# Attention on one core: the products of probabilities and values are issued in two bursts per group of heads in place of four single ones

## The chip, the cores and the metric

The kernel is one program on one NeuronCore of a Trainium2 chip. The time is device microseconds (us) of that core for one launch, as the median of several runs; the profiled execution is one such run, taken with the hardware profiler. TensorE is called PE here, its weight loads PEld, VectorE is DVE, ScalarE is ACT, GpSimd is POOL and the queue that issues the transfers is SP.

## What is computed

The input is four sequences of 512 tokens with 128 features. Six layers follow one another, each on layer-normed tokens with a residual sum: a mixture of 16 experts with half weight (stage `f0` in the kernel), causal attention with 16 heads of 8 features (`at`), the same mixture again (`f1`), a second mixture of 8 experts with a fixed capacity (`m0`), a gated linear recurrence (`rg`), and that second mixture again (`m1`). The change touches the attention alone:

```python
q = _proj_heads(in_features, q_proj_weight, h)
k = _proj_heads(in_features, k_proj_weight, h)
v = _proj_heads(in_features, v_proj_weight, h)
mask = jnp.triu(jnp.full((s, s), MASK_VAL, dtype=q.dtype), k=1)[None, None]
scores = jnp.einsum('bhqd,bhkd->bhqk', q, k) / sqrt(d_k) + mask
attn = jax.nn.softmax(scores, axis=-1)
out = jnp.einsum('bhqk,bhkd->bhqd', attn, v)
out = out.transpose(0, 2, 1, 3).reshape(b, s, -1)
return jnp.einsum('bsv,mv->bsm', out, o_proj_weight)
```

## The kernel before

Attention goes by groups of four heads: 4 sequences times 4 groups of heads make 16 groups. A sequence of 512 tokens is four blocks of 128. The causal mask leaves 10 of the 16 pairs of a query block and a key block, so a group has 10 units (`UN`), and the stage has 160 (`NU`).

Each unit is computed twice. In the first pass, `P1` (line 1255) writes the scores of one query block against one key block for four heads, 512 columns, into a PSUM bank; on the diagonal a second matmul adds the mask (line 1258). DVE reduces each such bank to its row maxima (`max_unit`, line 886, tile `tile_max`). After ten units DVE joins the maxima (line 891), PE transposes them (`M`, line 1236), ACT copies them to `mrow` (line 666), and a transfer puts them as an additional row under the queries. In the second pass, `P2` (line 1271) writes the transposed scores, with the maximum already taken off by that row, ACT takes the exponential into `pt` (`exp_unit`, line 633; key blocks 0 and 1 lie in `arena_f`, 2 and 3 in `pt_b`), and on a diagonal unit POOL clears the half above the diagonal (`diagonal`, line 532).

The units of the second pass are ordered by key block: 4 units for key block 0, 3 for block 1, 2 for block 2, 1 for block 3. `K_LAST` holds the index of the last one of each key block, which is [3, 6, 8, 9]; `K_DIAG` that of the first, [0, 4, 7, 9]. When a key block is complete, `PV` (line 1286) multiplies it with the values: four matmuls, one per head, each on its own strip of 32 columns of the array (`tile_position=(0, 32 h)`), 512, 384, 256 or 128 columns wide for key block 0, 1, 2 or 3. All four key blocks of a group add up in one PSUM bank, `YB`. Then ACT copies the bank to `ots` (`sums`, line 697), PE transposes it (`OT`, line 1294), and DVE divides by the sum of the probabilities, which is one of the columns (lines 938 and 940). The operands are float32, and each of the four matmuls shows in the trace as two, so that a `PV` is 8 weight loads and 8 matmuls.

The order of PE's instructions is written out by the loop that fills `plan_pe`. Stage `at` is 180 steps long (`STEPS`, that is 160 plus `V_LAG` = 20). Step i takes, in this order: `P1` of unit i; what `side` holds for the step (norms, transposes, projections, `M` and `OT`); `P2` of unit i - 17 (`P_LAG`); and `PV`, if unit i - 20 is the last of a key block. The other engines walk through the same steps in their own loops. In a group these are the steps whose number ends in 3, 6, 8 and 9: the `PV` of key block 0, 1, 2 and 3. `M` and `OT` of a group lie in a step that ends in 2. From step 160 on there is no `P1` any more.

The two passes share a ring of six PSUM banks (`slots`, `SL`). While both run, a `P1` waits until the maxima of the `P1` three steps earlier have been taken, and a `P2` until the exponentials three steps earlier are done. A `PV` waits for `exp_done` of the last unit of its key block and for `tri_done` of POOL; that of key block 0 also waits until `YB` of the group before has been copied. ACT waits, before it writes the diagonal unit of a key block into `pt`, until the `PV` of the same key block of the group before has been done (`pv_done`).

Of the kernel before, what the change touches and what calls it, by code (L numbers as in the profile page):

```python
# [15 lines left out]
TB = S // P  # L16
# [34 lines left out]
K_LAST = [K_UNITS.index((k, TB - 1)) for k in range(TB)]  # L51
# [4 lines left out]
def build(nc, x_in, wup, wdn, proj, w1, w2, vecs, bias0, b2, consts, out):  # L56
    ctx = ExitStack()
    with ctx:
# [165 lines left out]
        P_LAG, V_LAG = 17, 20  # L224
# [24 lines left out]
        for i in range(-40, NU + V_LAG + 20):  # L249
            for name, every, shift, count in (("S", UN * HG, -34, B), ("A", UN * HG, -30, B), ("T", UN * HG, -28, B),  # L250
# [3 lines left out]
                n, rest = divmod(i - shift, every)  # L254
# [14 lines left out]
        def downs_at(s, i):  # L269
            if s or i >= 15:  # L270
                return [i - 2] if i >= 2 else []
            return {2: [0], 9: [1, 2], 10: [3, 4], 11: [5, 6], 12: [7, 8], 13: [9, 10], 14: [11, 12]}.get(i, [])
# [22 lines left out]
        def beside(key, i):  # L295
            return side.get((key, i), ())
# [4 lines left out]
        nmisc, plan_pe, slots, norms = [], [], [], []  # L301

        def use(*op):
            plan_pe.append(op)
            nmisc.append(op)

        for key, count in KEYS:
            for i in range(count):
                if key == "at" and i < NU:
                    slots.append(("P1", i))  # L310
                    plan_pe.append(("P1", 0, i))
                for op in beside(key, i):
                    if op[0] == "G":
                        plan_pe.append(op)
                    if op[0] == "S":
                        norms.append(op[1:])
                    if op[0] == "W" and key != "at":
                        plan_pe.append(op)
                    elif op[0] in ("T", "R", "W", "R1", "C", "V", "Q", "K", "M", "OT", "FT", "PO", "YT"):
                        use(*op)  # L320
                if key in ("f0", "f1"):
                    if i < NF:
                        plan_pe.append(("up", int(key[1]), i))
                    for n in downs_at(int(key[1]), i):
                        plan_pe.append(("dn", int(key[1]), n))
                if key == "at":
                    if 0 <= i - P_LAG < NU:
                        slots.append(("P2", i - P_LAG))
                        plan_pe.append(("P2", 0, i - P_LAG))
                    g, n = divmod(i - V_LAG, UN)  # L330
                    if i >= V_LAG and n in K_LAST:
                        plan_pe.append(("PV", 0, TB * g + K_LAST.index(n)))
            if key in ("m0", "m1"):
                for e in range(-1, E1 + 1):
                    if e + 1 < E1:
                        use("XT", int(key[1]), e + 1)
                    if 0 <= e < E1:
                        plan_pe.append(("U1", int(key[1]), e))
                    if e >= 1:
                        plan_pe.append(("D1", int(key[1]), e - 1))  # L340
# [1136 lines left out]
```

## Time and profile before

| | |
|---|---|
| time, median of 3 runs | 647.01 us (643.46 to 650.44) |
| profiled execution, its own time | 644.97 us |
| its span, first to last instruction | 643.2 us |
| mean granted clock of PE | 0.932 of full speed |
| PE busy | 539.6 us, 84% of the span |
| DVE / ACT / POOL busy | 415.3 / 249.9 / 218.9 us |
| first P1 to last PV | 138.3 to 345.1 us |

The profiled execution lies 2.0 us under the median of the runs, and its time is 1.8 us more than its span. Times within the trace are us from the start of the span. A matmul row gives its start and its duration; matmuls are pipelined, so that durations overlap, and the distance from one start to the next is what an instruction takes of PE's time. A number in square brackets behind a row is the time that the engine sat idle before it, with the instruction whose end ended the idle time; "issue" there means that the profile shows nothing it waited for.

### The profile page before, as it was taken

Reading aid. Unit: us, or ns where it says so; the run is one execution under the profiler, and the core shown is the slowest. Engines: PE = TensorE matmul, PEld = TensorE weight load, DVE = VectorE, ACT = ScalarE, POOL = GpSimd, SP = SyncE. Lnnn points to the kernel's source line nnn. Section 1 sums busy time; section 2 is a strip of 40 time slices with the busy share of each in tenths; the row PEclk is TensorE's granted clock in tenths of the full one; section 3 lists DMA queues with packets and bytes.
Section 4 is the critical chain, followed back from the end, with each engine's and each line's share of the span. In section 5 each row is a group of like instructions: output and inputs, shape, how many; then the busy total and the mean of one; then the engine's idle time right before and its main releaser. Section 6 shows DMA issues by size and latency. Waiting matters only on the chain. (4 is left out here: it accounts for less than half of the span.)

```text
span 643.2 us, 9616 instructions
## 1 busy us (share of the span) xinstructions
PE 539.6 (84%) x3287; PEld 384.0 (60%) x3287; DVE 415.3 (65%) x1239; ACT 249.9 (39%) x439; POOL 218.9 (34%) x239
## 2 busy tenths in 40 slices
PE   5757998986997997899998989888988996676893
PEld 3636987764444443554544878777847954355593
DVE  5658776356775676778743786877555736585481
ACT  4233242221663554566566344442312305520130
POOL 2007444321221122212223443637450641227244
PEclk8888999986998999999999998889998999875998
DMA  8984133513331521522234240405012130111300
GB/s 288 379 209 132 37 132 101 177 30 121 101 98 40 153 61 48 167 64 68 77 123 176 120 150 3 140 26 155 12 43 71 39 91 1 33 34 47 79 27 30
DMA packets 45328, 62.46 MB, mean 97 GB/s; under 512 B 5890, under 2 KB 22816, under 8 KB 45024
## 3 DMA queue, kind: packets, MB, share of 16 engines
q1 hardware_dynamic: 43232, 58.02, 29.0%
q0 software_dynamic: 2048, 3.83, 1.8%
q8 instruction: 26, 0.43, 0.3%
q14 instruction: 22, 0.18, 0.1%
HBM read 40.77 MB, written 15.07 MB: 87 GB/s over the span
## 5 line engine op out<-in xcount | busy, mean ns | idle before, releaser
L886 DVE TENSOR_REDUCE tile_max<-ps 128x4 f32<-128x512 f32 x160 | 104.4, 685 | 34.2 <-PE ps L1258 18.2
L624 ACT ACTIVATE sil<-ps 128x512 f32<-128x512 f32 x72 | 43.0, 597 | 96.9 <-PE ps L1142 95.1
L633 ACT ACTIVATE arena_f<-ps 128x512 f32<-128x512 f32 x112 | 62.2, 598 | 40.2 <-PE ps L1271 39.7
L1271 PE MATMUL ps<-arena_r,krow 128*128 128x512 f32 x160 | 72.6, 463 | 0.5 <-ACT arena_f L633 0.4
L1255 PE MATMUL ps<-arena_r,qrow 128*128 128x512 f32 x160 | 71.2, 459 | 1.3 <-DVE xs L878 1.1
L1402 PE MATMUL ps<-maskb,identb 128*128 128x512 bf16 x247 | 61.4, 410 | 6.6 <-ACT mgb L599 5.2
L1140 PE MATMUL ps<-xh,wuh 128*128 128x512 f32 x144 | 65.4, 454 | 1.6 <-DVE act L873 1.5
L1215 PEld LDWEIGHTS ps<-wds,act 128*128 128x128 f32 x384 | 53.8, 206 | 12.1 <-POOL act L524 7.7
L1215 PE MATMUL ps<-wds,act 128*128 128x128 f32 x384 | 54.6, 291 | 7.1 <-POOL act L524 7.1
L1142 PE MATMUL ps<-xl,wuh 128*128 128x512 f32 x144 | 59.9, 416 | 0.0
L1141 PE MATMUL ps<-xh,wul 128*128 128x512 f32 x144 | 59.4, 412 | 0.0
L509 POOL TENSOR_TENSOR xs<-veps,mhalf 128x4 f32<-128x4 f32 x24 | 24.9, 1037 | 97.3 <-DVE veps L777 96.7
L524 POOL TENSOR_TENSOR act<-act,xf 128x512 f32<-128x512 f32 x28 | 36.6, 1307 | 57.1 <-DVE act L873 57.1
L873 DVE TENSOR_TENSOR act<-sil,ps 128x512 f32<-128x512 f32 x48 | 32.8, 684 | 34.9 <-ACT sil L624 34.4
L1255 PEld LDWEIGHTS ps<-arena_r,qrow 128*128 128x128 f32 x160 | 32.0, 201 | 34.2 <-DVE tile_max L886 18.6
L607 ACT CAST xh<-ps 128x512 fp32r<-128x512 f32 x24 | 14.1, 586 | 93.2 <-PE ps L1158 93.2
L1402 PEld LDWEIGHTS ps<-maskb,identb 128*128 128x128 bf16 x247 | 25.3, 104 | 38.0 <-issue 7.6
L1158 PE MATMUL ps<-cst,xn 128*128 128x128 f32 x96 | 16.8, 303 | 34.8 <-DVE xn L784 32.3
L532 POOL TENSOR_SCALAR_AFFINE_SELECT arena_f<-arena_f 128x512 f32<-128x512 f32 x32 | 20.3, 634 | 73.5 <-ACT arena_f L633 73.5
L532 POOL TENSOR_SCALAR_AFFINE_SELECT pt_b<-pt_b 128x512 f32<-128x512 f32 x32 | 20.3, 635 | 72.8 <-ACT pt_b L633 72.8
L784 DVE TENSOR_SCALAR xn<-xs 128x128 f32<-128x128 f32 x96 | 36.8, 464 | 4.4 <-POOL xs L509 4.4
L540 POOL DMA_INDIRECT disp<-xs,idx_s x32 | 31.9, 998 | 12.5 <-issue 7.3
(201 smaller groups left out, 1152.7 us busy)
## 6 DMA issues: line engine op xcount, KB each, us to landing
xf<-cw_rows SPq DMA_DIRECT2D x44, 256.0 KB, 3.6
cwb_own<-cw_rows SPq DMA_DIRECT2D x20, 256.0 KB, 3.7
arena_r<-qrow SPq DMA_DIRECT2D x2, 2048.0 KB, 17.7
arena_f<-in_w SPq DMA_DIRECT2D x2, 2048.0 KB, 10.0
qrow<-q_rows SPq DMA_DIRECT2D x16, 192.0 KB
arena_r<-k_rows SPq DMA_DIRECT2D x64, 48.0 KB
krow<-k_rows SPq DMA_DIRECT2D x16, 192.0 KB
arena_r<-q_rows SPq DMA_DIRECT2D x64, 48.0 KB
```

The source lines that it names most:

```text
L532: pool.affine_select(out=d, in_=d, compare_op=ALU.is_ge, fill=0.0, base=0, pattern=[[0, 4], [1, P]], channel_multiplier=-1).then_inc(tri_d ...
L624: sc.activation(sil[:, n % 2, :], GU[n % 2][:, 0, :], ACT.Silu).then_inc(silu_done, 1)
L633: sc.activation(pt[k][:, :, P * (t - k):P * (t - k) + P], src, ACT.Exp, scale=DH ** -0.5).then_inc(exp_done, 1)
L784: ins = v.tensor_scalar(tile(st, b, j), x[:, 0:P], x[:, R_MEAN:R_RSTD], x[:, R_RSTD:ROW], ALU.subtract, ALU.mult)
L886: v.tensor_reduce(tile_max[g % 2][:, t, k, :], src, X, ALU.max).then_inc(max_done, 1)
L1140: pe.matmul(dst, ah, bh, start=start, stop=False)
L1141: pe.matmul(dst, al, bh, start=False, stop=False)
L1142: return pe.matmul(dst, ah, bl, start=False, stop=stop)
L1215: ins = pe.matmul(YF[b % 2][:, P * j:P * j + P], slot_of(s, i)[:, P * j:P * j + P], wds[:, (k - 1) % NK, :], start=(k == 0 and j == 0), st ...
L1255: ins = pe.matmul(dst, qrow[g % 2][:, P * q:P * q + P], kz[g % 2][:, :, P * k:P * k + P], start=True, stop=(k < q))
L1271: pe.matmul(dst, krow[g % 2][:, P * k:P * k + P], qz[g % 2][:, :, P * t:P * t + P], start=True, stop=True).then_inc(p2_done, 1)
L1402: pe.matmul(SL[0], identb[:, :], maskb[:, :].unsqueeze(1).broadcast_to([P, 4, P]), start=True, stop=True)
```

## The change

The `PV` of key blocks 0 and 2 is no longer issued when its key block is complete. `K_LAST[1::2]` is [6, 9]: in a step that ends in 6, the `PV`s of key blocks 0 and 1 are issued one right behind the other, and in a step that ends in 9 those of key blocks 2 and 3. No instruction is added or taken away, and the waits of each are the same.

```diff
                     g, n = divmod(i - V_LAG, UN)
-                    if i >= V_LAG and n in K_LAST:
-                        plan_pe.append(("PV", 0, TB * g + K_LAST.index(n)))
+                    if i >= V_LAG and n in K_LAST[1::2]:
+                        k = K_LAST.index(n)
+                        plan_pe.append(("PV", 0, TB * g + k - 1))
+                        plan_pe.append(("PV", 0, TB * g + k))
```

PE, the middle of a group, first burst. `arena_r,qrow` is a P1, `arena_r,krow` a P2, `maskb,identb` the mask's matmul, and `arena_f 32x512` and `32x384` the PV of key blocks 0 and 1. Before:

```order
L1255 MATMUL ps<-arena_r,qrow 128x512
L1271 MATMUL ps<-arena_r,krow 128x512
L1286 MATMUL ps<-arena_f 32x512 x4
L1255 MATMUL ps<-arena_r,qrow 128x512
L1271 MATMUL ps<-arena_r,krow 128x512
L1255 MATMUL ps<-arena_r,qrow 128x512
L1258 MATMUL ps<-maskb,identb 128x512
L1271 MATMUL ps<-arena_r,krow 128x512
L1255 MATMUL ps<-arena_r,qrow 128x512
L1271 MATMUL ps<-arena_r,krow 128x512
L1286 MATMUL ps<-arena_f 32x384 x4
```

Now, with line numbers that are two higher:

```order
L1257 MATMUL ps<-arena_r,qrow 128x512
L1273 MATMUL ps<-arena_r,krow 128x512
L1257 MATMUL ps<-arena_r,qrow 128x512
L1273 MATMUL ps<-arena_r,krow 128x512
L1257 MATMUL ps<-arena_r,qrow 128x512
L1260 MATMUL ps<-maskb,identb 128x512
L1273 MATMUL ps<-arena_r,krow 128x512
L1257 MATMUL ps<-arena_r,qrow 128x512
L1273 MATMUL ps<-arena_r,krow 128x512
L1288 MATMUL ps<-arena_f 32x512 x4
L1288 MATMUL ps<-arena_f 32x384 x4
```

The PV of key block 0 has moved behind three further pairs of P1 and P2.

PE, the same group, second burst, where `pt_b,arena_f 32x256` and `32x128` are the PV of key blocks 2 and 3. Before:

```order
L1271 MATMUL ps<-arena_r,krow 128x512
L1286 MATMUL ps<-pt_b,arena_f 32x256 x4
L1255 MATMUL ps<-arena_r,qrow 128x512
L1258 MATMUL ps<-maskb,identb 128x512
L1271 MATMUL ps<-arena_r,krow 128x512
L1286 MATMUL ps<-pt_b,arena_f 32x128 x4
```

Now:

```order
L1273 MATMUL ps<-arena_r,krow 128x512
L1257 MATMUL ps<-arena_r,qrow 128x512
L1260 MATMUL ps<-maskb,identb 128x512
L1273 MATMUL ps<-arena_r,krow 128x512
L1288 MATMUL ps<-pt_b,arena_f 32x256 x4
L1288 MATMUL ps<-pt_b,arena_f 32x128 x4
```

The PV of key block 2 has moved behind one pair, up to that of key block 3.

PE, the end of the stage, where no P1 is left (`cst,pair` is OT). Before:

```order
L1271 MATMUL ps<-arena_r,krow 128x512 x2
L1294 MATMUL ps<-cst,pair 128x128 x4
L1271 MATMUL ps<-arena_r,krow 128x512 x2
L1286 MATMUL ps<-arena_f 32x512 x4
L1271 MATMUL ps<-arena_r,krow 128x512 x3
L1286 MATMUL ps<-arena_f 32x384 x4
L1286 MATMUL ps<-pt_b,arena_f 32x256 x4
L1286 MATMUL ps<-pt_b,arena_f 32x128 x4
```

Now:

```order
L1273 MATMUL ps<-arena_r,krow 128x512 x2
L1296 MATMUL ps<-cst,pair 128x128 x4
L1273 MATMUL ps<-arena_r,krow 128x512 x5
L1288 MATMUL ps<-arena_f 32x512 x4
L1288 MATMUL ps<-arena_f 32x384 x4
L1288 MATMUL ps<-pt_b,arena_f 32x256 x4
L1288 MATMUL ps<-pt_b,arena_f 32x128 x4
```

In the last group three of the four stood in a row already; now all four do.

## Rows read from the trace of the kernel before

**Rows 1.** The page, busy time of each engine over the span

```profile
PE 539.6 (84%) x3287; PEld 384.0 (60%) x3287; DVE 415.3 (65%) x1239; ACT 249.9 (39%) x439; POOL 218.9 (34%) x239
```

**Rows 2.** Stretches between two PVs of key block 0: us, busy by engine, clock, DMA

```profile
core 0: us, PE busy (x) PEld busy (x) DVE busy (x) ACT busy (x) POOL busy (x), PEclk, DMA share, GB/s
...
226.76:236.96 10.20, 9.85 (x62) 4.76 (x61) 7.25 (x14) 6.22 (x13) 2.54 (x4) 1.00 0.26 79
236.96:251.00 14.04, 10.77 (x67) 5.26 (x66) 10.57 (x28) 6.97 (x14) 3.46 (x5) 1.00 0.20 58
...
281.62:292.05 10.43, 9.93 (x63) 4.77 (x62) 10.09 (x41) 6.23 (x13) 2.54 (x4) 1.00 0.28 79
```

**Rows 3.** Timeline of PE's matmuls in one group: start, duration, instruction

```profile
234.60 0.40 PE L1255 MATMUL ps<-arena_r,qrow 128*128 128x512 f32 x1
...
236.41 0.39 PE L1255 MATMUL ps<-arena_r,qrow 128*128 128x512 f32 x1
236.64 0.40 PE L1271 MATMUL ps<-arena_r,krow 128*128 128x512 f32 x1
236.96 1.06 PE L1286 MATMUL ps<-arena_f 128*32 128x512 f32 x8
237.96 0.51 PE L1255 MATMUL ps<-arena_r,qrow 128*128 128x512 f32 x1
238.30 0.40 PE L1271 MATMUL ps<-arena_r,krow 128*128 128x512 f32 x1
238.54 0.40 PE L1255 MATMUL ps<-arena_r,qrow 128*128 128x512 f32 x1
...
239.80 0.85 PE L1286 MATMUL ps<-arena_f 128*32 128x384 f32 x8
240.58 0.50 PE L1255 MATMUL ps<-arena_r,qrow 128*128 128x512 f32 x1
```

**Rows 4.** Line 1286 alone, 236.9 to 237.5 us: count, durations in ns, starts

```profile
L1286 PEld LDWEIGHTS ps<-arena_f x8: 106/108/110, 237.0 to 237.0; 128*32 128x32 f32 x8
L1286 PE MATMUL ps<-arena_f x8: 592/605/617, 237.0 to 237.4; 128*32 128x512 f32 x8
```

**Rows 5.** Timeline, the PVs of key blocks 2 and 3 in three groups

```profile
190.71 0.42 PE L1286 MATMUL ps<-pt_b,arena_f 128*32 128x128 f32 x8 [0.40 <-POOL pt_b L532]
...
231.50 0.64 PE L1286 MATMUL ps<-pt_b,arena_f 128*32 128x256 f32 x8
232.07 0.50 PE L1255 MATMUL ps<-arena_r,qrow 128*128 128x512 f32 x1
232.42 0.39 PE L1258 MATMUL ps<-maskb,identb 128*128 128x512 bf16 x1
232.46 0.58 PE L1271 MATMUL ps<-arena_r,krow 128*128 128x512 f32 x1
232.97 0.42 PE L1286 MATMUL ps<-pt_b,arena_f 128*32 128x128 f32 x8
233.32 0.50 PE L1255 MATMUL ps<-arena_r,qrow 128*128 128x512 f32 x1
...
242.66 0.58 PE L1271 MATMUL ps<-arena_r,krow 128*128 128x512 f32 x1
243.64 0.43 PE L1286 MATMUL ps<-pt_b,arena_f 128*32 128x128 f32 x8 [0.40 <-POOL pt_b L532]
```

**Rows 6.** Timeline, DVE and POOL beside them

```profile
234.09 1.89 DVE L886 TENSOR_REDUCE tile_max<-ps 128x4 f32<-128x512 f32 x3 [0.25 <-PE ps L1258]
...
241.98 1.01 POOL L509 TENSOR_TENSOR xs<-veps,mhalf 128x4 f32<-128x4 f32 x1 [1.94 <-DVE veps L777]
```

**Rows 7.** Timeline of ACT's exponentials at the stage's end

```profile
335.99 1.58 ACT L633 ACTIVATE pt_b<-ps 128x512 f32<-128x512 f32 x3 [0.58 <-PE ps L1271]
337.66 1.83 ACT L633 ACTIVATE arena_f<-ps 128x512 f32<-128x512 f32 x3
...
342.67 1.58 ACT L633 ACTIVATE pt_b<-ps 128x512 f32<-128x512 f32 x3 [0.56 <-PE ps L1271]
```

## The prediction

> **What bounds the kernel now.** I read the page's first part, then busy time by stretches, then PE's matmuls one by one. The page says that PE is the busiest engine, 84% of the span, with DVE at 65% [rows 1]. The stretches show what that means in the attention: a group of heads without a norm or a projection beside it takes 10.20 us, of which PE is busy 9.85, DVE 7.25 and ACT 6.22, at full clock [rows 2]. The reader should then look whether PE really works or waits. From one start to the next a P1 or P2 takes 0.23 to 0.24 us [rows 3]. The stretch from 234.60 to 236.41, a P1, the mask, `M`, `OT` and a P2, takes 1.81, so 1.81 - 3 x 0.235 = 1.10 is for `M` and `OT`, PE's wait for ACT's copy between them included. The rest of a group is 20 passes and 4 masks, 24 x 0.235 = 5.64, and the four PVs. Their distances to the next P1 are 1.00, 0.78, 0.57 and 0.35 us for 512, 384, 256 and 128 columns [rows 3, 5]: 0.215 for each 128 columns and a constant of about 0.14. The columns make 10 x 0.215 = 2.15.
>
> The constant is not all. The PV starts 0.32 us after the P2 ahead of it in place of 0.235, which is 0.09 more, and the P1 behind it holds PE for 0.34 in place of 0.235, 0.105 more [rows 3]. So each stretch of PVs costs 0.09 + 0.14 + 0.105 = 0.34 us beyond its columns, on the way into the strips and out of them. A group adds up to 1.10 + 5.64 + 2.15 + 4 x 0.34 = 10.25, against 10.20 observed. So **PE's own work sets the pace** in a plain group, and 1.36 us of it is the price of going in and out of strips four times.
>
> **The change, part by part.**
>
> *Switches removed.* Groups 0 to 14 have four stretches of PVs now and two afterwards. The last group has two now, since its last three PVs already stand in a row, and one afterwards. That is 62 before, 31 after: 31 fewer. At 0.34 us each that is 10.5 us if PE bounds everywhere and the joint between two PVs is free.
>
> *The joint.* The trace has no two PVs that follow each other without a wait, so I bound it. Inside a PV of 512 columns the eight loads all start at 237.0 while the eight matmuls start in two rounds, 237.0 and 237.4 [rows 4]: the second half's weights are loaded beside the first half's matmuls, and the distance of the rounds is what the columns take. That bounds the joint at 0 from below. From above it is the whole switch, 0.34, and the change would then bring nothing. I take 0, since the next PV's first round needs just what that second round needed, strips of the same kind loaded while others run.
>
> *Three pairs that come ahead of the PV of key block 0, one ahead of that of key block 2.* PE's work for them is the same. P2 of unit 9 stands now just ahead of the first burst, and the PV of key block 3 comes later behind it: PV 0 (4 x 0.215 = 0.86) is added between them, one switch (0.34) taken away, so 0.5 us later. This matters where that PV waits for POOL. In a group without a norm it starts 0.51 us after the P2 record ahead of it, at 243.64 it starts 0.98 after, held by POOL's work on `pt_b` [rows 5], which had stood behind the norm's power of 1.01 us [rows 6]. The 0.47 goes. Two groups have this wait (190.71 and 243.64, in the groups with the norms of sequences 2 and 3 [rows 5]): **-0.9 us**. Next late is nothing there: without the norm that PV starts with no wait marked.
>
> *Reuse of `pt` and `YB`.* ACT may overwrite key block 0 of `pt` only after its PV, which now comes right ahead of the P2 whose result ACT would write there. The P2 stands behind the PV on the same engine, so the wait is over when the scores are. Cost 0; if PE ran the P2 first it would be one exponential late, about 0.6 us a group, but it does not. The copy of `YB`, `M`, `OT` and the transfer of the maxima keep their steps. SP's queue is passed by nothing.
>
> *Longer bursts for DVE and ACT.* PE leaves both alone for (4 + 3) x 0.215 + 0.34 = 1.85 us instead of at most 1.20. Against that stands a stretch of seven steps without a PV, from the step ending in 0 to that ending in 6. PE needs there 14 passes and 3 masks, 17 x 0.235 = 4.0, plus 1.1 for `M` and `OT` and 0.1 behind the burst: 5.2 us. DVE needs seven maxima at 0.63 (1.89 for three [rows 6]), 4.4, and for the joined maxima and `OT`'s division at most what is left of its 7.25, 7.25 - 10 x 0.63 = 0.95: up to 5.3. They are about equal, and the ring lets DVE lag by three units, 1.9 us, which it gains back in the burst. So nothing in a plain group. In the groups with the mixture's routing DVE is busy 10.09 of 10.43 us [rows 2]: there PE cannot gain 0.68, only some 0.3, and a backlog moves to the group behind. I take **+0.8 us** for those; the bounds are 0 (the next groups, with slack, absorb it) and 2 x 0.68 (two groups that gain nothing).
>
> *The end of the stage.* From 331 us on there is no P1, and ACT is close to being the bound: a run of exponentials takes 0.53 to 0.61 each where PE offers one in 0.235. ACT idles twice behind the PV of key block 0, 0.58 and 0.56 us [rows 7], because PE went to its strips before giving it more scores. Those 1.1 us go, because the P2s now come first. The three switches of that part are 1.0 of the 10.5 above, so I only take **+0.3** for what the last chain (exponential, POOL, last PV) doesn't return.
>
> Sum: -10.5 - 0.9 + 0.8 + 0.3 = -10.3 us. The profiled execution would go from 644.97 to 634.7. The median of the runs lies 2.0 above it; a shift of the same size gives **636.7 us**, a ratio of 0.984. Every later stage starts as much earlier and has nothing fixed in time that it waits for. About 1% is what a measurement of this kernel can tell from no change, as its three runs lie 1.1% apart.
>
> **The rivals.**
>
> *A. The joint is not free.* If the weights of the second PV can't be loaded while the first runs, the joint costs the 0.14 that stands between the last PV column and the next P1's start. A switch less is then worth 0.34 - 0.14 = 0.20, and 31 of them 6.2; with -0.9 and +1.1 this gives 647.0 - 6.0 = 641 us. For it: that 0.14 is there behind all four widths. Against it: the loads at 237.0, ahead of the round at 237.4 [rows 4]. The Trainium skill has a rule that speaks for this rival ("TensorE: Matmul & The Clock Gate", section "Part 3: Packing small matmuls — row/col tiling"): a weight load overlaps with matmuls in flight only when its row group differs; all PVs use the same rows. By that rule the sum would be this rival's; the trace agrees neither inside a PV nor between P1 and P2, where loads and matmuls of all rows overlap.
>
> *B. DVE takes the gain.* If PE, without PV 0 among its seven steps, waits for maxima there, a group follows DVE: 5.3 us in the stretch, 1.9 for the other three maxima, and some of the 2.8 of the bursts. If half of the switches' gain goes that way, the time is 642 to 644. For it: the seven steps are equal for PE and DVE. Against: 7.25 of 10.20 busy, and a lag of three units allowed.
>
> *C. Slower.* The PV of key block 0 now covers 1.34 us in which DVE catches up. Gone from that place, PE waits those 1.34 there, gets the 0.68 back, and loses 0.65 in each of 14 groups: +9 us, 656. It decides where DVE lags by three units at the step ending in 3. In the groups with a norm and projections DVE has 10.57 of 14.04 us [rows 2], much of it right there. Against: PE waits for the norm in these groups already, so that DVE is ahead again afterwards.
>
> *D. Nothing changes.* The joint costs the whole 0.34, or PE's gain is lost to its waits: 646 to 648. The order of PE's instructions does change as described, so that it would have to be the hardware.
>
> **How the numbers follow.** My forecast (633 to 639) has a chance of 0.68, A 0.13, B 0.09, D 0.04, C 0.06. The likeliest gives 636.7. The range: below, 10.5 + 0.9 without the losses and a median 2 to 3 us lower than average, 632.5; above it takes in A and the near half of B, 642.5. C, D and the rest of B stay outside, with the far ends of the forecast, together under 0.2. Faster by over 1% means under 640.5: the forecast and about half of A with a bit of B, 0.78. Within 1%: the rest of A and B, and D, 0.16. Slower: 0.06.
>
> **What would show it.** In the changed kernel the plain group should take 9.5 us in place of 10.20, with the burst of 512 and 384 columns 1.65 us from its first start to the next P1, and that of 256 and 128 columns 0.79. The round of the second PV should follow 0.43 after that of the first. The wait for POOL in the second burst should be gone, and ACT's two pauses at the end of the stage. A joint of 0.14 or more shows A. P1s that start late with DVE's `tile_max` as what ended the wait, in the steps ending in 3 to 6, show B or C. The prediction would be wrong if those waits appear in plain groups, or if the clock, full here, falls in them.

## The result, and the profile after

The changed kernel takes 636.69 us (median of 6 runs, 635.03 to 639.09), against 646.57 us before (6 runs, 643.46 to 650.44): a ratio of 0.985, 95% interval 0.981 to 0.989. The forecast was 636.7. The profiled execution took 637.0 us, with a span of 635.3 us, 7.9 us less than the span before.

The page's first part of the changed kernel, to set beside [rows 1]. The work on DVE, ACT and POOL is as it was:

```profile
PE 530.7 (84%) x3287; PEld 388.1 (61%) x3287; DVE 414.1 (65%) x1239; ACT 249.4 (39%) x439; POOL 218.9 (34%) x239
```

PE was given nothing less to do, and shows 8.9 us less busy time. In the rows below, the P1 behind a burst, whose own weight load starts together with it at 225.30, lasts 0.50 us, and a P1 or P2 whose load ran earlier 0.39 to 0.40; there are fewer of the first kind now.

The timeline of PE's matmuls in a plain group of the changed kernel, to set beside [rows 3, 5]:

```profile
223.34 0.40 PE L1273 MATMUL ps<-arena_r,krow 128*128 128x512 f32 x1
223.66 1.71 PE L1288 MATMUL ps<-arena_f 128*32 128x512 f32 x16
225.30 0.50 PE L1257 MATMUL ps<-arena_r,qrow 128*128 128x512 f32 x1
225.64 0.40 PE L1273 MATMUL ps<-arena_r,krow 128*128 128x512 f32 x1
...
226.61 0.58 PE L1273 MATMUL ps<-arena_r,krow 128*128 128x512 f32 x1
227.13 0.86 PE L1288 MATMUL ps<-pt_b,arena_f 128*32 128x256 f32 x16
227.92 0.50 PE L1257 MATMUL ps<-arena_r,qrow 128*128 128x512 f32 x1
```

The two products of 512 and 384 columns now stand as one row of 16 matmuls. The burst takes 1.64 us to the next P1 (225.30 - 223.66) and the second one 0.79. The forecast had 1.65 and 0.79, that is the columns, 0.215 for each 128, plus 0.14 once. So nothing is paid between the two of a pair. Line 1288 alone, in a window that closes at 224.6 us, shows why:

```profile
L1288 PEld LDWEIGHTS ps<-arena_f x16: 106/110/110, 223.7 to 224.6; 128*32 128x32 f32 x16
L1288 PE MATMUL ps<-arena_f x12: 486/592/617, 223.7 to 224.6; 128*32 128x512 f32 x8, 128*32 128x384 f32 x4
```

The matmuls start in rounds of four, and the third round, which belongs to the second product, starts at 224.6, less than half a microsecond behind the second round at 224.1. The weight loads of the burst stand in the timeline of PEld:

```profile
223.66 0.16 PEld L1288 LDWEIGHTS ps<-arena_f 128*32 128x32 f32 x8 [0.37 <-issue]
224.12 0.13 PEld L1288 LDWEIGHTS ps<-arena_f 128*32 128x32 f32 x4 [0.30 <-POOL pt_b L534]
224.55 0.13 PEld L1288 LDWEIGHTS ps<-arena_f 128*32 128x32 f32 x4 [0.30 <-issue]
```

The eight at 223.66 are those of the first product. The second product's first four ran at 224.12, beside the first product's second round, and its last four at 224.55, beside its own first round.

To follow the whole stage I cut it at the start of each `OT`. Segment g then runs from the `OT` of group g - 1 to that of group g, and holds the four products of group g. This is busy time by segments of the changed kernel (us, PE, PEld, DVE, ACT, POOL, clock, DMA share, GB/s), groups 5 to 9 and group 13:

```profile
220.77:230.25 9.48, 9.14 (x61) 5.03 (x61) 6.97 (x14) 6.22 (x12) 2.53 (x5) 1.00 0.28 86
230.25:243.14 12.89, 10.01 (x65) 5.43 (x65) 10.74 (x28) 6.86 (x13) 3.92 (x6) 1.00 0.20 62
243.14:258.93 15.79, 14.00 (x80) 8.72 (x80) 9.28 (x23) 7.57 (x15) 2.32 (x4) 0.89 0.43 131
258.93:274.84 15.91, 13.19 (x94) 8.58 (x94) 12.13 (x23) 9.89 (x17) 3.18 (x6) 1.00 0.23 70
274.84:285.98 11.14, 9.69 (x61) 4.96 (x62) 10.00 (x38) 6.34 (x12) 2.65 (x5) 1.00 0.24 74
...
316.67:326.86 10.19, 8.22 (x57) 4.37 (x57) 5.61 (x11) 6.03 (x12) 2.45 (x5) 1.00 0.41 120
```

The same cut of the kernel before:

```profile
225.47:235.68 10.21, 9.86 (x61) 4.77 (x62) 7.28 (x14) 6.23 (x12) 2.55 (x5) 1.00 0.26 79
235.68:249.71 14.03, 10.77 (x65) 5.26 (x65) 10.87 (x28) 6.96 (x13) 3.90 (x6) 1.00 0.21 61
249.71:264.61 14.90, 13.12 (x79) 7.22 (x80) 9.17 (x23) 7.46 (x15) 2.31 (x4) 1.00 0.43 128
264.61:280.34 15.73, 13.65 (x93) 8.39 (x94) 11.81 (x23) 9.99 (x17) 3.18 (x6) 1.00 0.28 81
280.34:290.77 10.43, 9.93 (x62) 4.76 (x62) 9.36 (x34) 6.22 (x12) 2.65 (x5) 1.00 0.26 74
```

Read the two blocks line by line. The plain group 5 gives 0.73 us, group 6 (with a norm, where PE waited for POOL) 1.14. Group 7 takes 0.89 more, but its clock is 0.89: PE ran at 1.2 GHz for part of it, where the profile before had 2.4 GHz throughout. To compare such segments I use an estimate: the length times the clock, which is what the segment would take at full clock if PE set its pace all along. For group 7 that is 15.79 x 0.89 = 14.05, or 0.85 less than before. Groups 8 and 9 are at full clock in both, and they gave nothing: +0.18 and +0.71. The experiments ask about each of these.

### The profile page after: what moved, and what is told of

Its sections match the earlier page's. It is cut to its first block and busy times, and to the rows that moved or that the text cites. A ratio compares the mean times of both kernels' runs of the same rounds, so it can differ in the third digit from the quotient of the medians.

```text
span 635.3 us, 9616 instructions
## 1 busy us (share of the span) xinstructions
PE 530.7 (84%) x3287; PEld 388.1 (61%) x3287; DVE 414.1 (65%) x1239; ACT 249.4 (39%) x439; POOL 218.9 (34%) x239
## 5 line engine op out<-in xcount | busy, mean ns | idle before, releaser
L888 DVE TENSOR_REDUCE tile_max<-ps 128x4 f32<-128x512 f32 x160 | 102.4, 684 | 28.6 <-PE ps L1260 14.8
L1257 PE MATMUL ps<-arena_r,qrow 128*128 128x512 f32 x160 | 68.7, 442 | 2.2 <-DVE xs L880 1.1
L1217 PEld LDWEIGHTS ps<-wds,act 128*128 128x128 f32 x384 | 52.4, 201 | 11.5 <-POOL act L526 7.2
L1217 PE MATMUL ps<-wds,act 128*128 128x128 f32 x384 | 53.1, 285 | 6.5 <-POOL act L526 6.5
L1160 PEld LDWEIGHTS ps<-cst,xn 128*128 128x128 f32 x96 | 11.5, 156 | 43.5 <-issue 37.5
```

Of the source, the lines that this page charges most:

```text
L888: v.tensor_reduce(tile_max[g % 2][:, t, k, :], src, X, ALU.max).then_inc(max_done, 1)
L1217: ins = pe.matmul(YF[b % 2][:, P * j:P * j + P], slot_of(s, i)[:, P * j:P * j + P], wds[:, (k - 1) % NK, :], start=(k == 0 and j == 0), st ...
L1257: ins = pe.matmul(dst, qrow[g % 2][:, P * q:P * q + P], kz[g % 2][:, :, P * k:P * k + P], start=True, stop=(k < q))
```

## The experiments

Each run comes with its ratio to the kernel before, which ran beside it on the same chip. The experiments ran in three sessions, in which the kernel before had medians of 649.3 us (e1 to e4), 647.9 (e5 to e7) and 648.7 (e8 and e9), so that across sessions the ratios are to be compared and not the medians. The last five columns are segments of each kernel's one profile, in us.

| kernel | stretches of products | median us | ratio (95%) | group 5 | 6 | 8 (clock) | 9 | 13 |
|---|---|---|---|---|---|---|---|---|
| before | 62 | 646.6 | 1 | 10.21 | 14.03 | 15.73 (1.00) | 10.43 | 9.82 |
| changed | 31 | 636.7 | 0.985 (0.981 to 0.989) | 9.48 | 12.89 | 15.91 (1.00) | 11.14 | 10.19 |
| e1, pairs split by a P2 | 62 | 648.1 | 0.999 (0.995 to 1.003) | 10.16 | 13.70 | 17.76 (0.90) | 11.14 | 9.79 |
| e2, first pair only | 46 | 640.1 | 0.986 (0.981 to 0.991) | 9.84 | 13.21 | 16.39 (1.00) | 10.78 | 9.46 |
| e3, second pair only | 47 | 644.7 | 0.994 (0.991 to 0.998) | 9.85 | 14.03 | 17.82 (0.82) | 11.01 | 10.68 |
| e4, all four | 16 | 639.1 | 0.986 (0.981 to 0.991) | 9.35 | 14.36 | 18.90 (0.91) | 10.41 | 9.83 |
| e5, all four, later | 16 | 636.9 | 0.984 (0.981 to 0.987) | 9.34 | 14.10 | 18.85 (0.91) | 10.42 | 9.36 |
| e6, by group | 34 | 632.1 | 0.976 (0.972 to 0.979) | 9.49 | 12.88 | 16.08 (1.00) | 10.42 | 9.55 |
| e7, weights later | 31 | 636.0 | 0.981 (0.979 to 0.984) | 9.49 | 12.88 | 17.53 (0.90) | 10.66 | 9.03 |
| e8, together | 31 | 634.4 | 0.980 (0.975 to 0.985) | 9.49 | 13.03 | 18.05 (0.91) | 10.39 | 9.02 |
| e9, changed again | 31 | 638.1 | 0.984 (0.979 to 0.990) | 9.49 | 12.88 | 17.51 (0.90) | 11.13 | 9.03 |

**e1: the place of the change without its bursts.** The P2 of the step stands between the two products:

```diff
+                    pair = i >= V_LAG and n in K_LAST[1::2]
+                    if pair:
+                        plan_pe.append(("PV", 0, TB * g + K_LAST.index(n) - 1))
                     if 0 <= i - P_LAG < NU:
                         slots.append(("P2", i - P_LAG))
                         plan_pe.append(("P2", 0, i - P_LAG))
+                    if pair:
+                        plan_pe.append(("PV", 0, TB * g + K_LAST.index(n)))
```

> The products stand in the same steps as in the changed kernel, but the P2 of the step is put between the two of a pair, so that there are 62 stretches of strips again, as before the change. Theory S (each stretch costs 0.34 us on the way in and out, and the gain is their number): 31 stretches more than the changed kernel, 10.5 us, so 646 to 647 us, the ratio to before 0.998 to 1.001. Rival P (the gain comes from the later place of the products, which lets P1 and P2 run ahead): the place is that of the changed kernel, so 637 us, ratio 0.985.

The timeline of PE in group 5 of this kernel shows what one matmul between the two costs:

```profile
230.74 1.07 PE L1289 MATMUL ps<-arena_f 128*32 128x512 f32 x8
231.74 0.49 PE L1274 MATMUL ps<-arena_r,krow 128*128 128x512 f32 x1
232.16 0.85 PE L1289 MATMUL ps<-arena_f 128*32 128x384 f32 x8
232.94 0.50 PE L1258 MATMUL ps<-arena_r,qrow 128*128 128x512 f32 x1
```

From the first product to the P1 behind the second it takes 2.20 us, where the burst took 1.64 and a P2 in a row takes 0.235: 0.33 too much. The run gave back the whole gain (ratio 0.999) and the plain group is at 10.16. Theory S holds, and rival P falls: in a plain group the later place by itself gives 0.05 us. At two kinds of places it gives more. Group 2, where PE waited for POOL, takes 13.55 us for 14.02 before, and the last segment 6.23 for 6.73, with as many stretches as before. One segment doesn't follow the stretches: group 9 takes 11.14 us here as in the changed kernel, with two stretches more.

**e2 and e3: one pair alone.** The condition and the list become `n in (6, 8, 9)` with `{6: (0, 1), 8: (2,), 9: (3,)}[n]` for e2, and `n in (3, 6, 9)` with `{3: (0,), 6: (1,), 9: (2, 3)}[n]` for e3:

```diff
-                    if i >= V_LAG and n in K_LAST[1::2]:
+                    if i >= V_LAG and n in (6, 8, 9):
+                        for k in {6: (0, 1), 8: (2,), 9: (3,)}[n]:
+                            plan_pe.append(("PV", 0, TB * g + k))
```

> Only key blocks 0 and 1 go in one burst, 2 and 3 stay single: 46 stretches of strips, 16 fewer than before. Theory S: 16 x 0.34 = 5.4 us less, 0.9 less for POOL's wait (the product of key block 3 comes later behind the last P2), and about 1.5 us back where the product of key block 0 stood beside DVE's work for the norm and the routing: 641 to 643 us, ratio 0.992 to 0.994. If the pairs' gain was all in the second one, 647.

> Only key blocks 2 and 3 go in one burst: 47 stretches, 15 fewer than before. Theory S: 15 x 0.34 = 5.1 us less; POOL's wait stays (the product of key block 3 is no later), and eats the 0.34 of its two groups; nothing is uncovered: 642 to 643 us, ratio 0.992 to 0.994. In the trace the wait of DVE's ol_ ahead of the transpose in the group of the second norm should be 0.9 us as before, not 1.95.

```profile
222.92:232.76 9.84, 9.50 (x62) 4.94 (x62) 7.09 (x14) 6.12 (x12) 2.54 (x5) 1.00 0.29 81
```

This is segment 5 of e2; that of e3 takes 9.85. One stretch less gives 0.36 us whichever pair it is, and two give 0.73. So the price is one for a stretch, whether 512 and 384 columns are joined or 256 and 128. Group 6 tells the pairs apart: 13.21 with the first pair, 14.03 with the second one, which is the time before. With the second pair alone POOL's wait stays and eats its 0.36, as expected. In the whole time e3 is within its forecast (0.994 for 0.992 to 0.994). e2 gained more than forecast, 0.986 for 0.992 to 0.994. Its segments don't show that gain: 1 to 15 sum to 169.0 us against 174.3 before, 5.3 less, at about the same time at half clock (3.5 and 3.4 us). The interval of the ratio reaches to 0.991, which is 5.9 us, so that the rest stays open.

e3 leaves the product of key block 0 in its old place, and that settles one point and opens another. In group 8 the transpose of the norm waits for DVE's `ol_` as long as before the change, 0.94 us, as expected; with the first pair joined (e2 and the changed kernel) it is 1.95. In group 9 "nothing is uncovered" fails: it takes 11.01 us (clock 0.98) for 10.43 before, with one stretch less, and a P1 waits for its maxima at another place, ahead of the last pair:

```profile
288.71 0.49 PE L1256 MATMUL ps<-arena_r,qrow 128*128 128x512 f32 x1 [0.73 <-DVE tile_max L887]
```

**e4 and e5: all four in one burst.** In e4 in the step ending in 6, in e5 in the step ending in 7 between P1 and P2:

```diff
-                    if i >= V_LAG and n in K_LAST[1::2]:
+                    if i >= V_LAG and n == 6:
+                        for k in range(TB):
+                            plan_pe.append(("PV", 0, TB * g + k))
```

> All four products of a group in one burst, in the step ending in 6: 16 stretches, 15 fewer than the changed kernel. Theory S: 5.1 us less than the changed kernel, 631.5 us, and a plain group at 9.5 - 0.34 = 9.15 us. The copy of the values on ACT no longer waits about 3 us for a later product, up to 1 us less twice. Against it: the product of key block 3 comes only 1.9 us of columns behind the last P2, whose exponential and POOL's work take about 1.6 us and ACT's queue; if it waits 0.5 us in each group, 8 us are lost: 640. Rival D (DVE is the bound once PE leaves it alone for 2.5 us, as it may lag by 1.9 us only): 0.6 us lost per group, so 638 to 641, with waits for tile_max behind the burst.

> All four products in one burst again, but in the step ending in 7, between its P1 and its P2, so that the last exponential and POOL's work have one P1 more of time. The run with all four in the step ending in 6 gave 9.35 us for a plain group, 0.14 less than pairs, where a whole stretch less should give 0.34. Theory W (the missing 0.2 is a wait for the last exponential and POOL inside the burst): 9.15 here. Rival D (it is DVE or ACT, starved by a burst of 2.5 us and the bound afterwards): 9.35 or more again. Groups 2 and 6, where POOL's power for the norm came in between, 13.3 to 14.3 us. In all 636 to 639, ratio 0.982 to 0.986.

A plain group takes 9.35 and 9.34, 0.14 less than with pairs in place of the 0.34 to 0.36 of a stretch. The timeline of PE in e5:

```profile
223.40 1.71 PE L1287 MATMUL ps<-arena_f 128*32 128x512 f32 x16
224.93 0.83 PE L1287 MATMUL ps<-pt_b,arena_f 128*32 128x256 f32 x16
225.69 0.50 PE L1272 MATMUL ps<-arena_r,krow 128*128 128x512 f32 x1
...
228.80 0.27 PE L1237 MATMUL ps<-cst,mpad 128*128 128x128 f32 x1
229.60 0.66 PE L1295 MATMUL ps<-cst,pair 128*128 128x128 f32 x4 [0.53 <-ACT mrow L667]
```

The burst takes 2.29 us, just the ten times 0.215 and one 0.14: all three joints are free and nothing waits inside, so theory W falls. What is missing is at the end of the group: `OT` starts 0.80 us behind `M` in place of 0.61. ACT, which the burst left without scores for 2.33 us, is still busy with two exponentials and starts the copy of the maxima 0.51 us behind `M` in place of 0.31. e4 has the same wait of 0.53 there. Rival D was right in kind, with ACT and not DVE as the late one. In groups 2 and 6 it is worse. This is e4 in group 6:

```profile
232.70 0.61 PE L1287 MATMUL ps<-pt_b,arena_f 128*32 128x256 f32 x8
235.08 0.42 PE L1287 MATMUL ps<-pt_b,arena_f 128*32 128x128 f32 x8 [1.77 <-POOL pt_b L533]
```

POOL comes to the last diagonal only after the norm's power, and PE waits 1.8 us for it inside the burst (14.36 for 12.89). Group 8 loses too: the transpose of the norm waits 2.53 us for DVE in e4, and the segment takes 18.90 us at a clock of 0.91, by the estimate 17.2, for 15.91 with pairs. So does group 14, 7.33 for 6.12, where `OT` waits 1.31 us for ACT's copy of the sums. Groups 3 and 7 gained instead: 13.06 each, where group 7 takes 14.90 before, and with pairs 14.05 by the estimate. ACT's copy of the values had waited for the last product of just these groups, 6.5 us in two waits; in e4 and e5 that product comes three steps earlier, ahead of the copy, and the wait for it is gone. The effects nearly cancel in the sum, so that 15 stretches less brought nothing over pairs.

**e6: the best order for each group.**

```diff
+                    if i >= V_LAG:
+                        if g in (3, 7):
+                            now = {6: (0, 1, 2, 3)}
+                        elif g in (8, 9):
+                            now = {3: (0,), 6: (1,), 8: (2,), 9: (3,)}
+                        elif g == 13:
+                            now = {6: (0, 1), 8: (2,), 9: (3,)}
+                        else:
+                            now = {6: (0, 1), 9: (2, 3)}
```

> Pairs as in the changed kernel, except: groups 3 and 7 all four in the step ending in 6, groups 8 and 9 (the second norm and the routing) four single ones as before the change, group 13 the first pair and two single ones. Theory C (in groups 8 and 9 the single products cover DVE's and ACT's work, so the change gained nothing there): the segments of groups 8 and 9 go back to 15.7 and 10.4 us from 15.9 and 11.1 (at full clock). Groups 3 and 7 come to about 13.1 from 14.9 or more, as in the run with all four. Rival: their length is set by something else, and they stay at 15.9 and 11.1. In all 4 to 5 us under the changed kernel, ratio 0.976 to 0.980, if the clock is the same.

The run gave 632.12 us, ratio 0.976, as expected. Group 3 took 14.99 us at a clock of 0.81, group 7 the expected 13.06 at full clock. Segments 7 to 9 of its profile:

```profile
241.50:254.56 13.06, 11.84 (x80) 7.54 (x80) 7.99 (x18) 7.49 (x15) 1.91 (x3) 1.00 0.43 128
254.56:270.64 16.08, 13.63 (x93) 8.37 (x94) 12.51 (x28) 10.00 (x17) 3.61 (x6) 1.00 0.31 94
270.64:281.06 10.42, 9.91 (x61) 4.75 (x62) 9.35 (x34) 6.23 (x12) 2.66 (x5) 1.00 0.24 74
```

Theory C's forecast for group 9 is met: with four single products it is back at 10.42. It fails for group 8, which did not come back (16.08; the changed kernel has 15.91). But here group 7, with all four in one burst, is 1.0 us shorter than with pairs by the estimate, so that group 8 starts from another state, and this is no clean test of it.

**e7: the weights' broadcasts last.**

```diff
-                if g == NG - 2:
-                    weights_in(1, 0, range(1, 7))
             max_in(NG - 1)
+            weights_in(1, 0, range(1, 7))
```

> The changed kernel with one thing moved on the queue of transfers: the six broadcasts of the next stage's expert weights, 1.5 MB, are issued behind the last group's maxima and not ahead of group 14's. Theory T (the first P2 of group 14 waited about 1 us because its maxima landed behind these broadcasts): the segment of group 13 falls from 10.2 to 9.2 us, and P2 follows the P1 behind the burst by 0.34 us in place of 1.42. Rival: the P2 waits for its queries and keys or for something on ACT, and the segment stays at 10.2. In all 1 us less than the changed kernel, ratio 0.983, hard to tell from its 0.985 but plain in the trace; slower by 1 to 3 if the next stage then waits for its weights.

Segment 13 fell to 9.03 as theory T has it. But e9, without this edit, has 9.03 too. The first profile's 10.19, with its P2 1.42 us behind the P1, was one execution's late transfer: the maxima were issued at 316.65 and took 5.9 us to land, that is until about 322.55, and the P2 started at 322.63; in e9 they took 4.4 us. That the broadcasts are the cause is not shown, and the 0.981 of this run can't be told from 0.984.

**e8 and e9: the parts together, and the changed kernel again.** e8 is e6 with pairs in groups 8 and 13 and with the edit of e7.

> The parts that paid, together: pairs in most groups, all four in the step ending in 6 in groups 3 and 7, four single ones in group 9, and the expert weights' broadcasts behind the last maxima. Sum by segments, against the run by groups (632.1, ratio 0.976): group 8 back to pairs, -0.2 us (15.9 for 16.1); group 13 a pair with its maxima in time, -0.5 (9.0 for 9.55). So ratio 0.974 to 0.976, 631 to 632 us at a before of 648. Rival (the gains of groups 3, 7 and 9 are one profile's accident and not the order's): segments 9 and 13 back at 11.1 and 10.2, and the ratio at 0.983.

> The changed kernel once more, on the chip of the run above, for a second profile. If the order of the instructions sets the segments, the plain groups are 9.49 again, group 9 takes 10.7 to 11.1, group 13 takes 10.2 by its late maxima, and what differs from the first profile is where the clock fell to half (10.1 us in the segments 1 to 15 there, 3.4 in the profile before the change). Ratio 0.985 as before, within 0.4%.

e9 repeats the changed kernel at 0.984. In the same session e8 is at 634.4 against e9's 638.1 us, the better by 0.6%, but its ratio of 0.980 misses the expected 0.974 to 0.976, and it can't be told from e6, whose interval it overlaps. Its segments 9 and 13 are as expected (10.39 and 9.02), so that the rival falls. In the profiles, segments 1 to 15 take 165.2 us in e8 and 163.2 in e6; by the estimate 1.6 of these 2.0 us are the clock's, as in segment 7 of e8:

```profile
241.87:256.08 14.21, 13.00 (x79) 8.60 (x79) 8.17 (x18) 7.60 (x15) 1.90 (x3) 0.91 0.40 122
```

The same instructions take 13.06 in e6 at full clock. e6 has the lowest ratio measured.

## Why the prediction was right, point by point

**PE sets the pace, and a stretch costs 0.34 us.** Right. The plain groups fell by 0.72 to 0.73 us, 0.36 for each stretch removed, and e1, e2 and e3 gave the same price from three sides: 0.33 for one put back, 0.36 for one pair, whichever. With 31 stretches at 0.36 that is 11.2 us, where the sum had 10.5. The 0.36 is measured in plain groups; for the others it is carried over.

**The joint is free.** Right, down to the 1.64 us of the burst, and for three joints in a row in e5. Rival A falls. The prediction cites for it a rule of the Trainium skill ("TensorE: Matmul & The Clock Gate", "Part 3: Packing small matmuls — row/col tiling") by which a load overlaps with matmuls in flight only when its row group differs. The trace does not agree with it as it is put there: all of these use the same 128 rows, and the loads at 224.12 ran beside a round. The same section also lets a load into the background weight buffer run ahead of matmuls in flight, which the prediction left out and which would fit; no run here shows which buffer a load goes to.

**POOL's wait goes, -0.9.** Right: the last pair of groups 2 and 6 starts 0.51 and 0.52 us behind its P2 in place of 0.98, and group 6 gained 1.14 in all, 0.4 more than a plain one. e3 shows the counterpart.

**The routing groups, +0.8: mis-sized.** This is the term of the sum that was off most. Groups 8 and 9 took 0.9 us more than before at full clock, where two plain groups gave 1.45: 2.3 us are missing, which is outside the stated bounds of 0 and 2 x 0.68. In group 9 a P1 waits for DVE where the product of key block 0 used to stand, and again behind the burst. This is PE in the changed kernel:

```profile
278.03 0.50 PE L1257 MATMUL ps<-arena_r,qrow 128*128 128x512 f32 x1 [0.68 <-ACT pt_b L635]
...
281.95 0.50 PE L1257 MATMUL ps<-arena_r,qrow 128*128 128x512 f32 x1 [0.43 <-DVE tile_max L888]
```

The waiting instruction is a P1, which here waits for the maxima of three steps earlier, whatever engine the row names; DVE is busy for 10.0 of this segment's 11.14 us with the routing between its maxima. In the kernel before, the product stood in this place and covered it. The first of the two waits, 0.68 to 0.70 us, is in all seven profiles in which the product has left its place in group 9 and in none of the four in which it stays. That is rivals B and C, right in their mechanism, but in one group and not in fourteen. The place of this product is not all that sets the length, though: e3 has it in its old place and takes 11.01, e7 has the changed kernel's order and takes 10.66, and e4, with all four products in the step ending in 6, is at 10.41. How much of the 11.14 each part causes stays open. In group 8 the product moved away from ahead of a chain of DVE's, and the transpose of the norm waits for it longer:

```profile
264.06 0.66 PE L1160 MATMUL ps<-cst,xn 128*128 128x128 f32 x4 [1.95 <-DVE ol_ L947]
```

Before, that wait was 0.94 us, and e3, with the first product in its old place, has 0.94 again, so that the wait's 1.0 us is the place's. The transpose itself stands 5.13 us into the segment, against 5.33 before: DVE's chain sets its time in both, and the product, which used to fill PE's wait ahead of it, now takes PE's time behind it. I had asked of the first product only what DVE needs on average, not which chain ran beside it. In e6, behind a shorter group 7, the product is back and the wait is 1.3 us, so that no run returns the whole segment to 15.7.

**The end of the stage, +0.3 on top of three stretches.** Segments 14 and 15 gave 0.60 and 0.67 us, the same in e9. Segment 13 gave 0.79 in e9 and nothing in the first profile, where a transfer was late. In e9 that is 2.06 us for five stretches, 1.8 at 0.36, so the +0.3 was too cautious. The pauses were not gone as forecast: of ACT's 0.58 and 0.56 us the second went, and a pause of 0.44 stands, at 330.78, where there was none. In the last segment the gain is the pause's rather than the stretch's: e1 takes 6.23 us there with both stretches, 0.50 of the 0.67.

**The sum.** -11.2 for the stretches, -0.9 for POOL's wait and +2.3 for groups 8 and 9 are -9.8 us, and the medians differ by 9.9. That the forecast met the median to the digit is luck: the terms were off by 0.7, 1.5 and 0.3, not all in one direction, and the median before, 647.0 when the forecast was made, came down to 646.6. The profiled executions differ by only 8.0 us. Of these, 5.8 us lie in segments 1 to 15, in which PE was at half clock for 3.4 us in the profile before and for 10.1 us in that after. If PE set the pace all along there, the clock cost 3.4 us of the difference, and at equal clock it would be 9.2 (10.2 with e9's profile). This is an estimate.

**Rival C's price.** The prediction has the product of key block 0 cover 1.34 us, which counts the 0.14 behind the last column twice; by its own terms it is 4 x 0.215 + 0.34 = 1.20, the loss 0.52 in each of 14 groups, and the rival 654 us in place of 656. Nothing else hangs on it.

## What to carry to other kernels

Where an engine pays for a change of its mode, count the changes and read the price from starts: the distance to the next instruction against the width gives a constant, and that constant is what grouping saves. Group as far as the engines beside it have work in store, and look at each place from which a piece of work is taken away: what waited in its shadow comes into the light there. All four products in one burst brought group 7 from 14.90 us before to 13.06, and group 6 from 12.89 with pairs to 14.36, so the order is best chosen group by group.

## What the runs showed of the hardware

In these traces the 32-column strips take new weights without a pause while matmuls of the same strips run (a burst of four products: 2.29 us for 2.15 us of columns), but going from the whole array to the strips and back costs 0.33 to 0.36 us, the same for the pair of 512 and 384 columns (e2) as for that of 256 and 128 (e3).

PE's granted clock falls to half for a few microseconds behind some of the long waits of the stage and not behind others, for the same instructions. The one kernel with two profiles shows it: group 8 is at full clock in the first and takes 15.91 us, and is at 0.90 in e9 and takes 17.51. This is the changed kernel in group 6 to 7 (stretches of PE's busy time and clock):

```profile
240.00:243.00 3.00, 0.96 (x5) 0.56 (x5) 2.18 (x4) 0.75 (x2) 0.21 (x1) 1.00 0.00 0
243.00:246.00 3.00, 2.86 (x9) 2.48 (x10) 1.24 (x3) 1.11 (x3) 0.00 (x0) 0.53 0.01 3
```

PE was busy a third of the first stretch, waiting for the norm, and ran at 1.2 GHz in the next, which it needed in full. In the profile before the same wait was followed by full clock. The segments 1 to 15 hold 3.4 to 13.8 us at half clock (the length of each times twice what its clock lacks to 1) in the eleven profiles of these kernels. Half of that is at most what the clock costs, so up to 5 us between two of these profiles, half of what this change is worth. How much it varies for one kernel is not shown by them: the changed kernel has 10.1 and 10.2 us. But the runs of the kernel before in the three sessions, with a mean granted clock of 0.916 to 0.946 over the launch, lie between 641.8 and 651.9 us, mostly the longer the lower the clock. Comparing segments at the same clock is what made single groups readable.
